# A cross-attention and feed-forward stack on one core: who does the early work of the prologue, and in which order

## Chip, cores and metric

The kernel runs on one core of a Trainium2 chip. The metric is the device time of one execution in microseconds (us), as the median of several runs.

## What is computed

Four blocks work on `x` of 8 x 128 x 128 (batch, position, feature), each adding to it:

```python
x = x + _L0_xattn_ref(ctx, ctx, _layernorm(x), mask, after_mask, ...)
x = x + _L0_ffn_ref(_layernorm(x), ...)
x = x + _L1_xattn_ref(_layernorm(x), ctx, ctx, ...)
x = x + _L1_ffn_ref(_layernorm(x), ...)
```

The change lies in the first block, cross attention of 16 heads of 8 features with a relative-position term and a mask:

```python
q = (queries @ Wq + bq).reshape(N, Q, H, D)      # queries: the normalised x
k = (keys @ Wk + bk).reshape(N, K, H, D)         # keys: the context
energy = jnp.einsum('nqhd,nkhd->nhqk', q, k)
energy = energy + jnp.einsum('nqhd,qkhd->nhqk', q, rel)
energy = jnp.where(mask == 0, jnp.float32(-1e+20), energy)
attn = jax.nn.softmax(energy / jnp.sqrt(jnp.float32(D)), axis=3)
```

The second block is a feed-forward with fake quantisation, the third a second cross attention, the fourth two layers of local attention with rotary tables and a gated feed-forward.

## The kernel before

The whole problem lives on chip: features or positions on 128 partitions, the 1024 (batch, position) columns along the free axis. Each engine has one hand-written instruction list, and the engines wait for one another on named semaphores; nothing reorders them.

**Prologue.** SyncE starts eight loads in a row: `X`, `const`, `ctxT`, `w_x` (first attention's weights), the integer mask into `OT` (called `maskT`), then three more weight loads. VectorE normalises `X` into `Y` row block by row block (`norm`, L743), makes constants, and splits the relative-position table `w_x[A_REL]` into two bf16 parts `relA` and `relB` (`split_stationary`, L759 to L767). TensorE projects the keys of head group 0 (`project`, L256) as soon as `ctxT` and `w_x` are there, then turns the eight blocks of `Y` (`transpose_norm`, L250), then projects queries 0, keys 1, queries 1 and the values. ScalarE moves the projections from PSUM with the bias (`take_projection`, L1192 for a bf16 copy where one is asked for, L1193 for the float32 one into `full`) and the turned rows into `YT` (`take_norm`, L1198). VectorE then splits keys 0 into `stA` and `stB` (`split_stationary`: float32 minus its bf16 copy, a cast, a subtraction, two half copies) and queries 0 into three bf16 terms in `part` (`split_moving`: steps 0 to 4, L783 to L791; step 0 is the cast of the float32 rows, step 2 that of the rest).

**Chunk loop.** The scores of the first attention come in 32 chunks of 8 queries of all batches, 16 for each head group. TensorE's `score_chunk(c)` (49 matmuls, L244) needs ring slot `c` and, in its first matmul, the penalties `pen_b`; `turn_chunk` (L340) and `shift_chunk` follow for earlier chunks, and from chunk 10 on `weigh_values` (L362) as well. VectorE, for each `c`, reduces the turned scores to their maximum (L916) and builds ring slot `c + 3` with three multiplications (`set_ring`, L805). Behind that stands extra work in some chunks: the values at `c = 2`, the five steps of splitting queries 1 into `part1` at `c = 3..7`, the five steps of splitting keys 1 at `c = 8..12`. ScalarE copies each chunk's scores into `St` (L1227) and takes the exponential (L1233).

**GpSimd.** Its list is short: the mask penalties (`pen_b` = -2^66 where the mask is 0, L1444), the output bias of the first attention added to `X` (`add_bias(0)`, L1441), six small products that make the rotary tables `tabs` (L1454, L1456; first read by `rotate` in the fourth block), the bias of the second attention (`add_bias(1)`), two memsets, and six additions in the fourth block.

Of the kernel before, what the change touches and what calls it, by code (L numbers as in the profile page):

```python
# [17 lines left out]
ALU = mybir.AluOpType  # L18
ACT = mybir.ActivationFunctionType
AX = mybir.AxisListType  # L20

P = 128
NB = 8
T = NB * P
# [67 lines left out]
def build(nc, x_d, ctxT_d, maskT_d, const_d, l0_d, ffn0_d, l1_d, f_d, out_d):  # L92
    with ExitStack() as stack:
# [146 lines left out]
        def _(pe):  # L240
# [52 lines left out]
                i.then_inc(sem("wo_ps"), 1)  # L293


            pe.wait_ge(sem("ctx_in"), 16)
            pe.wait_ge(sem("l0_in"), 16)
            project(w_x, A_WK, ctxT, 0, 0)
            pe.wait_ge(sem("const_in"), 16)
            transpose_norm(0)  # L300
            pe.wait_ge(sem("yT"), 2)
            project(w_x, A_WQ, YT, 0, 1)
            project(w_x, A_WK, ctxT, 1, 2)
# [405 lines left out]
        def _(dve):  # L709
# [69 lines left out]
            def split_moving_step(f, g, k):  # L779

                p = (part, part1)[g][:, :, :]
                if k == 0:
                    step(v.tensor_copy(p[:, 0, :], f))  # L783
                elif k == 1:
                    step(v.tensor_tensor(rest[:, :], f, p[:, 0, :], ALU.subtract))
                elif k == 2:
                    step(v.tensor_copy(p[:, 1, :], rest[:, :]))
                elif k == 3:
                    step(v.tensor_tensor(p[:, 2, :], rest[:, :], p[:, 1, :], ALU.subtract))
                else:  # L790
                    step(v.tensor_copy(p[0:64, 2, :], p[0:64, 0, :]))  # L791

            def split_moving(f, g=0):

                for k in range(5):
                    split_moving_step(f, g, k)
                    settle()

# [71 lines left out]
            def quantise_weight(k):  # L870

                if k == 0:
# [26 lines left out]
            dve.wait_ge(sem("l0_in"), 16)  # L899
            split_stationary(w_x[:, A_REL:A_REL + 512], relA[:, :, :].rearrange("p g j -> p (g j)"),  # L900
                             relB[:, :, :].rearrange("p g j -> p (g j)"), 512)
            dve.wait_ge(sem("proj"), 1)
            dve.wait_ge(sem("st_set"), 1)
            split_stationary(full[:, 0, :], stA[:, 0, :], stB[:, 0, :], T)
# [5 lines left out]
            for c in range(G * NCH):  # L910
# [13 lines left out]
                    set_ring(c + RING - 1)  # L924
                if c == 2:
                    take_values(0)
                if 3 <= c < 8:
                    if c == 3:
                        dve.wait_ge(sem("proj"), 4)
                    settle()  # L930
                    split_moving_step(full[:, 3, :], 1, c - 3)
                if 8 <= c < 13:
                    settle()
                    split_stationary_step(full[:, 1, :], stA[:, 1, :], stB[:, 1, :], T, c - 8)
                if c == NCH:
                    step(v.memset(V1[:, :, :, D:D + 1], 1.0))
                if c == NCH + 1:
# [228 lines left out]
        def _(act):  # L1166
# [42 lines left out]


            norm_root(0)
            act.wait_ge(sem("l0_in"), 16)
            take_projection(0, w_x, 0, 0, A_BQK + 2, stA[:, 0, :])
            take_norm(0)
            take_projection(1, w_x, 2, 2, A_BQK)
            take_projection(2, w_x, 1, 4, A_BQK + 3, stA[:, 1, :])
            take_projection(3, w_x, 3, 2, A_BQK + 1)
            pt = PT[:, :].rearrange("p (h n q) -> p h n q", h=HG, n=NB)
            for i in range(G * NCH + 2):
                if i == 8:  # L1220
                    act.wait_ge(sem("ffn0_in"), 16)
                    a(clipe[:, :], w_f0[:, Q_CLIP:Q_CLIP + 2], ACT.Exp, scale=-1.0).then_inc(sem("clip_exp"), 1)
                if i < G * NCH:
                    act.wait_ge(sem("scores"), i + 1)
                    if i >= 2:
                        act.wait_ge(sem("turned"), i - 1)
                    a(St[:, i % 2, :], ps[:, i % 4, :], ACT.Copy).then_inc(sem("st_copied"), 1)  # L1227
                if i >= 2:
                    c, q = i - 2, (i - 2) % NCH * QC
                    act.wait_ge(sem("shifted"), c + 1)  # L1230
                    if c >= NCH and c % (NCH // 2) == 0:
                        act.wait_ge(sem("o_ps"), 2 * (c // (NCH // 2)) - 2)
                    a(pt[:, :, :, q:q + QC], ps[:, c % 4, :].rearrange("p (n q h) -> p h n q", q=QC, n=NB),  # L1233
                      ACT.Exp, scale=SOFT).then_inc(sem("expd"), 1)
            take_projection(4, w_x1, 0, 0, B_BQK + 1)
            take_output(0, 0)
            act.wait_ge(sem("wqT_ps"), 1)
# [196 lines left out]
        def _(pool):  # L1434
# [4 lines left out]
            def add_bias(k, bo, y):  # L1439
                pool.wait_ge(sem("y"), y)  # L1440
                g_.tensor_tensor(X[:, :, :], X[:, :, :], row(bo), ALU.add).then_inc(sem("bias_added"), 1)  # L1441

            pool.wait_ge(sem("mask_in"), 16)
            g_.tensor_scalar(pen_b[:, :, :].rearrange("p n q -> p (n q)"), maskT, 0, MASKED,  # L1444
                             ALU.is_equal, ALU.mult).then_inc(sem("penalties"), 1)
            pool.wait_ge(sem("l0_in"), 16)
            add_bias(0, w_x[:, A_BO:A_BO + P], NB)

            pool.wait_ge(sem("f_in"), 32)
            pool.wait_ge(sem("const_in"), 16)  # L1450
            rot = const[:, C_ROT:C_ROT + 256].rearrange("p (s c j) -> p c s j", s=2, c=2)
            for l in range(2):
                sc = w_f[:, l, F_SC:F_SC + P].rearrange("p (s j) -> p s j", s=2)
                g_.tensor_tensor(tabs[:, l, 0, :, :], rot[:, 0], sc, ALU.mult).then_inc(sem("pool_steps"), 1)  # L1454
                for k in (0, 32):
                    i = g_.tensor_tensor(tabs[:, l, 1, :, k:k + 32], rot[:, 1, :, k:k + 32], sc[:, :, 32 - k:64 - k], ALU.mult)  # L1456
                    i.then_inc(sem("tables") if l == 1 and k == 32 else sem("pool_steps"), 1)
            pool.wait_ge(sem("l1_in"), 16)
            add_bias(1, w_x1[:, B_BO:B_BO + P], 3 * NB)

            pool.wait_ge(sem("bias_added"), 2)
            g_.memset(hT[64:128, :, 0:1], 0.0).then_inc(sem("h_zeroed"), 1)
            pool.wait_ge(sem("h_zeroed"), 1)
            pool.wait_ge(sem("scores1"), G * NB)
            g_.memset(VL[:, :, :, LD:LD + 1], 1.0).then_inc(sem("local_zeroed"), 1)
            bias_row = lambda t: t.rearrange("p (o e) -> p o e", o=1).to_broadcast([P, 4, P])
# [46 lines left out]
```

## Time and profile before

| what | us |
|---|---|
| median of 2 runs | 538.38 (536.81 to 539.95) |
| the profiled execution, its own time | 539.22 |
| its span, first to last instruction | 537.4 |
| TensorE busy / VectorE busy / ScalarE busy / GpSimd busy | 432.0 / 380.0 / 219.7 / 21.6 |
| first matmul of the chunk loop starts at | 28.17 |

Start times count from the first instruction. 1.8 us of the execution's own time lie outside the span. Busy shares are averages over stages that have different limits, so a stage is read from its own rows.

### The profile page before, as it was taken

The numbers are of one execution on the slowest core, as the hardware profiler recorded it, in microseconds if no ns is written. First come the engines' busy times: TensorE is split into PE (matmuls) and PEld (weight loads), VectorE is DVE, ScalarE is ACT, GpSimd is POOL, SyncE is SP. The second block draws the span as 40 slices with busy tenths as digits, with TensorE's granted clock in tenths as the row PEclk, the third lists the DMA queues.
The fourth block names the chain that finished last, engine by engine and source line by source line (L and its number), as shares of the span: only waits on it lengthen the run. The fifth ranks groups of instructions, "written<-read, shape, count | busy, mean of one in ns | idle before, by whom it ended". The sixth has DMA issues, their size and how long they took to land.

```text
span 537.4 us, 10458 instructions
## 1 busy us (share of the span) xinstructions
PE 432.0 (80%) x4396; PEld 329.4 (61%) x4397; DVE 380.0 (71%) x746; ACT 219.7 (41%) x376; POOL 21.6 (4%) x21
## 2 busy tenths in 40 slices
PE   3687899999965367998995799978875798996756
PEld 1377899999851225886763567656633566775543
DVE  6989987777778866666666688883267587886332
ACT  1423333332224515544533454446344345543521
POOL 2600000000000010000000000000000000001010
PEclk9989999999975559989978899999899999998978
DMA  8300010000000000000000000000000000000000
GB/s 342 160 2 2 2 32 4 3 2 2 2 2 0 0 1 0 1 2 0 1 1 0 0 1 2 1 1 1 0 1 1 0 1 2 1 0 2 0 21 20
DMA packets 1630, 8.31 MB, mean 15 GB/s; under 512 B 176, under 2 KB 176, under 8 KB 1328
## 3 DMA queue, kind: packets, MB, share of 16 engines
q1 hardware_dynamic: 1584, 7.65, 3.7%
q8 instruction: 35, 0.57, 0.4%
q14 instruction: 11, 0.09, 0.0%
HBM read 7.12 MB, written 0.52 MB: 14 GB/s over the span
## 4 chain that ended last, share of the span: by engine, by line
PE 61%; DVE 25%; ACT 8%; issue 5%; DMA 1%; DVEq 0%; ACTq 0%
PE ps L244 15%; PE ps L514 8%; PE ps L362 6%; PE ps L586 5%; PE ps L495 4%; PE ps L622 4%; PE ps L468 4%; PE ps L566 3%; DVE blk L805 3%; PE ps L576 3%; PE ps L340 2%; PE ps L482 2%; PE ps L631 2%; ACT blk L1312 1%; DVE PT L1034 1%
## 5 line engine op out<-in xcount | busy, mean ns | idle before, releaser
L1227 ACT ACTIVATE St<-ps 128x512 f32<-128x512 f32 x32 | 19.1, 598 | 74.5 <-PE ps L244 74.5
L514 PE MATMUL ps<-w_f,full 128*128 128x512 f32 x96 | 47.9, 637 | 1.3 <-ACT full L1280 1.3
L1056 DVE TENSOR_TENSOR blk<-ps,tabs 128x1024 f32<-128x1024 f32 x16 | 19.6, 1224 | 35.3 <-ACT blk L1287 35.3
L362 PE MATMUL ps<-V,PT 128*64 128x9 f32 (+1 forms) x640 | 35.5, 195 | 0.0
L362 PEld LDWEIGHTS ps<-V,PT 128*64 128x64 f32 (+1 forms) x640 | 33.1, 130 | 2.9 <-issue 0.3
L495 PEld LDWEIGHTS ps<-part,PT 128*128 128x128 f32 x256 | 31.1, 199 | 5.8 <-ACT PT L1365 3.3
L916 DVE TENSOR_REDUCE mneg<-ps 128x4 bf16<-128x512 f32 x32 | 22.0, 686 | 15.7 <-PE ps L340 15.6
L514 PEld LDWEIGHTS ps<-w_f,full 128*128 128x128 f32 x96 | 19.7, 209 | 21.4 <-issue 18.4
L1030 DVE TENSOR_REDUCE m<-ps 128x8 f32<-128x1024 f32 x16 | 19.5, 1220 | 17.4 <-PE ps L468 17.4
L495 PE MATMUL ps<-part,PT 128*128 128x9 f32 x256 | 31.6, 260 | 0.1
L586 PE MATMUL ps<-blk,PT 128*128 128x65 f32 x256 | 31.6, 276 | 0.0
L586 PEld LDWEIGHTS ps<-blk,PT 128*128 128x128 f32 x256 | 30.0, 192 | 2.4 <-issue 1.0
L805 DVE TENSOR_TENSOR blk<-blk,const 128x512 bf16<-128x512 bf16 x48 | 30.2, 683 | 0.0
L805 DVE TENSOR_TENSOR blk<-part,const 128x512 bf16<-128x512 bf16 x48 | 30.0, 679 | 0.1
L244 PEld LDWEIGHTS ps<-blk,stA 128*128 128x128 bf16 x512 | 26.7, 100 | 4.1 <-issue 0.6
L1356 ACT ACTIVATE PT<-PT 128x1024 f32<-128x1024 f32 x16 | 16.9, 1056 | 29.4 <-DVE PT L1034 29.4
L576 PE MATMUL ps<-const,PT 128*128 128x128 f32 x128 | 17.9, 285 | 12.7 <-ACT blk L1312 12.7
L1287 ACT ACTIVATE blk<-ps 128x1024 f32<-128x1024 f32 x16 | 16.4, 1024 | 27.3 <-PE ps L514 27.3
L1319 ACT ACTIVATE PT<-ps 128x1024 f32<-128x1024 f32 x16 | 16.4, 1023 | 27.3 <-PE ps L244 27.3
L244 PE MATMUL ps<-blk,stA 128*128 128x64 bf16 x512 | 27.5, 195 | 0.0
L244 PE MATMUL ps<-blk,relA 128*128 128x64 bf16 x512 | 27.3, 195 | 0.0
L622 PE MATMUL ps<-YT,w_f 128*128 128x512 f32 (+1 forms) x48 | 25.0, 658 | 2.7 <-ACT YT L1339 2.7
(213 smaller groups left out, 994.6 us busy)
## 6 DMA issues: line engine op xcount, KB each, us to landing
w_f<-f_dram SPq DMA_DIRECT2D x2, 1689.0 KB, 13.6
w_x<-l_dram SPq DMA_DIRECT2D x1, 774.0 KB, 6.7
w_f<-ffn_dram SPq DMA_DIRECT2D x1, 561.0 KB, 8.2
X<-x_dram SPq DMA_DIRECT2D x1, 512.0 KB, 3.7
ctxT<-ctxT_dram SPq DMA_DIRECT2D x1, 512.0 KB, 4.9
OT<-maskT_dram SPq DMA_DIRECT2D x1, 512.0 KB, 7.5
out_dram<-Z SPq DMA_DIRECT2D x2, 256.0 KB, 2.0
rest<-l_dram SPq DMA_DIRECT2D x1, 385.0 KB, 4.7
```

The lines of the kernel that those rows point to most:

```text
L244: return mm(out, l, r, start=start, stop=False, skip_group_check=True)
L362: i = mm(o[:, n % 4, h, :], pt[:, h, n, q:q + r], V[:, n, HG * g + h, :], start=(n % 4 == 0 and h == 0), stop=True, skip_group_check=True)
L468: i = mm(ps[:, 2 * g + c, :].rearrange("p (h k) -> p h k", h=4), full[r:r + 64, 2, P * n:P * (n + 1)], kblk[r:r + 64, 4 * c:4 * c + 4, n, ...
L495: i = mm(o[:, n % 2, HG * g + h, :], P1[:, u % 2, P * h:P * (h + 1)], V1[:, n, HG * g + h, :], start=(u % 4 == 0 and h == 0), stop=True, s ...
L514: i = mm(ps[:, c, :], hT[:, n, :], W[:, F_QKV + 512 * c:F_QKV + 512 * (c + 1)], start=True, stop=True)
L576: i = tr(ps[:, 5 + c, P * j:P * (j + 1)], S1[:, n % 2, P * (4 * c + j):P * (4 * c + j + 1)], ident)
L586: i = mm(ps[:, 5 + h // 4, 65 * (h % 4):65 * (h % 4 + 1)], P1[:, n % 2, P * h:P * (h + 1)], VL[:, n % 3, s, :], start=(h % 4 == 0), stop=T ...
L622: i = mm(ps[0:r, unit_banks[u][m], :], W[:, F_W1 + HID * m + P * t:F_W1 + HID * m + P * t + r], YT[:, 512 * c:512 * (c + 1)], start=True, ...
L805: i = v.tensor_tensor(ring[:, c % RING, b, :, :, :], src.to_broadcast([P, NB, QC, HG]), keep.to_broadcast([P, NB, QC, HG]), ALU.mult)
L916: v.tensor_reduce(mneg[:, c % 2, :], ps[:, 4 + c % 2, :].rearrange("p (j k) -> p j k", j=4), AX.X, ALU.max).then_inc(sem("chunk_max"), 1)
L1030: step(v.tensor_reduce(m1[:, u % 2, :], s, AX.X, ALU.max))
L1056: step(v.tensor_tensor(heads(R[:, n % 2, :]), u, tab[:, 0].to_broadcast([P, 2, LH, LD]), ALU.mult))
```

## The change

GpSimd's mask penalties go to VectorE, between the split of the relative-position table and the split of keys 0. GpSimd's first bias addition now waits for the scores of chunk 11 (`scores` at 12), and the six table products stand behind the second bias and a memset, and wait for the first two score groups of the second attention. TensorE turns the normalised rows ahead of the key projection, and ScalarE takes them first. Step 0 of both `split_moving` calls becomes a second ScalarE pass over the query projection (as keys have it already). Two float32-to-bf16 casts inside the chunk loop (step 2 of queries 1, step 1 of keys 1) go to ScalarE, at its turns 5 and 8, with a semaphore each way (`rest1`, `cast1`), and VectorE's extra steps are gathered in other chunks.

```diff
@@ tensor
+            pe.wait_ge(sem("const_in"), 16)
+            transpose_norm(0)
             pe.wait_ge(sem("ctx_in"), 16)
             pe.wait_ge(sem("l0_in"), 16)
             project(w_x, A_WK, ctxT, 0, 0)
-            pe.wait_ge(sem("const_in"), 16)
-            transpose_norm(0)
             pe.wait_ge(sem("yT"), 2)
@@ vector
-                if k == 0:
-                    step(v.tensor_copy(p[:, 0, :], f))
...
-                for k in range(5):
+                for k in range(1, 5):
...
+            dve.wait_ge(sem("mask_in"), 16)
+            v.tensor_scalar(pen_b[:, :, :].rearrange("p n q -> p (n q)"), maskT, 0, MASKED,
+                            ALU.is_equal, ALU.mult).then_inc(sem("penalties"), 1)
             dve.wait_ge(sem("proj"), 1)
...
-                if 3 <= c < 8:
-                    if c == 3:
-                        dve.wait_ge(sem("proj"), 4)
+                if c == 3:
+                    dve.wait_ge(sem("proj"), 4)
+                    v.tensor_tensor(rest[:, :], full[:, 3, :], part1[:, 0, :], ALU.subtract).then_inc(sem("rest1"), 1)
+                if c == 5:
+                    dve.wait_ge(sem("cast1"), 1)
+                    split_moving_step(full[:, 3, :], 1, 3)
+                if c == 6:
                     settle()
-                    split_moving_step(full[:, 3, :], 1, c - 3)
-                if 8 <= c < 13:
+                    split_moving_step(full[:, 3, :], 1, 4)
+                    v.tensor_tensor(rest[:, :], full[:, 1, :], stA[:, 1, :], ALU.subtract).then_inc(sem("rest1"), 1)
+                if c == 8:
+                    dve.wait_ge(sem("cast1"), 2)
+                    split_stationary_step(full[:, 1, :], stA[:, 1, :], stB[:, 1, :], T, 2)
+                if c == 9:
                     settle()
-                    split_stationary_step(full[:, 1, :], stA[:, 1, :], stB[:, 1, :], T, c - 8)
+                    split_stationary_step(full[:, 1, :], stA[:, 1, :], stB[:, 1, :], T, 3)
+                    settle()
+                    split_stationary_step(full[:, 1, :], stA[:, 1, :], stB[:, 1, :], T, 4)
@@ scalar
             norm_root(0)
+            take_norm(0)
             act.wait_ge(sem("l0_in"), 16)
             take_projection(0, w_x, 0, 0, A_BQK + 2, stA[:, 0, :])
-            take_norm(0)
-            take_projection(1, w_x, 2, 2, A_BQK)
+            take_projection(1, w_x, 2, 2, A_BQK, part[:, 0, :])
             take_projection(2, w_x, 1, 4, A_BQK + 3, stA[:, 1, :])
-            take_projection(3, w_x, 3, 2, A_BQK + 1)
+            take_projection(3, w_x, 3, 2, A_BQK + 1, part1[:, 0, :])
...
+                if i == 5:
+                    act.wait_ge(sem("rest1"), 1)
+                    a(part1[:, 1, :], rest[:, :], ACT.Copy).then_inc(sem("cast1"), 1)
+                if i == 8:
+                    act.wait_ge(sem("rest1"), 2)
+                    a(left_b, rest[:, :], ACT.Copy).then_inc(sem("cast1"), 1)
@@ gpsimd
-            pool.wait_ge(sem("mask_in"), 16)
-            g_.tensor_scalar(pen_b[:, :, :].rearrange("p n q -> p (n q)"), maskT, 0, MASKED,
-                             ALU.is_equal, ALU.mult).then_inc(sem("penalties"), 1)
-            pool.wait_ge(sem("l0_in"), 16)
+            pool.wait_ge(sem("scores"), 12)
             add_bias(0, w_x[:, A_BO:A_BO + P], NB)
 
+            pool.wait_ge(sem("l1_in"), 16)
+            add_bias(1, w_x1[:, B_BO:B_BO + P], 3 * NB)
...
+            pool.wait_ge(sem("scores1"), 2)
             pool.wait_ge(sem("f_in"), 32)
```

On ScalarE, ahead of the chunk loop, this stands in a row before (`stA` and `part` are the bf16 copies, `full` the float32 rows, `YT` the turned normalised rows):

```order
L1181 ACTIVATE r<-lnv 128x8
L1192 ACTIVATE stA<-ps,w_x 128x1024
L1193 ACTIVATE full<-ps,w_x 128x1024
L1198 ACTIVATE YT<-ps 128x512 x2
L1193 ACTIVATE full<-ps,w_x 128x1024
L1192 ACTIVATE stA<-ps,w_x 128x1024
L1193 ACTIVATE full<-ps,w_x 128x1024 x2
```

and this now (`blk` is here the buffer that holds `part1`):

```order
L1192 ACTIVATE r<-lnv 128x8
L1209 ACTIVATE YT<-ps 128x512 x2
L1203 ACTIVATE stA<-ps,w_x 128x1024
L1204 ACTIVATE full<-ps,w_x 128x1024
L1203 ACTIVATE part<-ps,w_x 128x1024
L1204 ACTIVATE full<-ps,w_x 128x1024
L1203 ACTIVATE stA<-ps,w_x 128x1024
L1204 ACTIVATE full<-ps,w_x 128x1024
L1203 ACTIVATE blk<-ps,w_x 128x1024
L1204 ACTIVATE full<-ps,w_x 128x1024
```

The turned rows have moved to the front, and the two query projections are read twice.

On VectorE, from the reduction of chunk 3 on, this stands in the chunk loop before (`mneg` is the maximum, `blk<-part` a ring slot, the other `blk` and `rest` rows are the split of queries 1):

```order
L916 TENSOR_REDUCE mneg<-ps 128x4
L805 TENSOR_TENSOR blk<-part,const 128x512 x3
L783 CAST blk<-full 128x1024
L916 TENSOR_REDUCE mneg<-ps 128x4
L805 TENSOR_TENSOR blk<-part,const 128x512 x3
L785 TENSOR_TENSOR rest<-full,blk 128x1024
L916 TENSOR_REDUCE mneg<-ps 128x4
L805 TENSOR_TENSOR blk<-part,const 128x512 x3
L787 CAST blk<-rest 128x1024
L916 TENSOR_REDUCE mneg<-ps 128x4
L805 TENSOR_TENSOR blk<-part,const 128x512 x3
L789 TENSOR_TENSOR blk<-rest,blk 128x1024
```

and this now, from chunk 3 to chunk 6 (two pairs of a reduction and a ring slot stand between):

```order
L930 TENSOR_TENSOR rest<-full,blk 128x1024
L917 TENSOR_REDUCE mneg<-ps 128x4
L803 TENSOR_TENSOR blk<-part,const 128x512 x3
L917 TENSOR_REDUCE mneg<-ps 128x4
L803 TENSOR_TENSOR blk<-part,const 128x512 x3
L787 TENSOR_TENSOR blk<-rest,blk 128x1024
L917 TENSOR_REDUCE mneg<-ps 128x4
L803 TENSOR_TENSOR blk<-part,const 128x512 x3
L789 COPY blk<-blk 64x1024
L937 TENSOR_TENSOR rest<-full,stA 128x1024
```

Both casts have left the list, chunk 4 has no extra work, and the first subtraction for keys 1 (L937) has come forward from chunk 8 to chunk 6.

## Rows read from the trace of the kernel before

**Rows 1.** Busy us (instructions) of TensorE, its loads, VectorE, ScalarE, GpSimd; clock; DMA.

```profile
40.00:60.00 20.00, 15.66 (x369) 14.03 (x366) 20.00 (x34) 7.40 (x14) 0.00 (x0) 1.00 0.01 2
60.00:110.00 50.00, 50.00 (x1049) 46.18 (x1048) 41.92 (x72) 17.79 (x30) 0.00 (x0) 1.00 0.04 11
```

**Rows 2.** The chain that ended last, start and duration, up to chunk 11.

```profile
8.18 2.14 DVE Y L743 x8
...
14.73 2.41 DVE relA L767
17.23 1.24 DVE rest L759
...
26.13 1.91 DVE blk L805 x3
28.17 5.20 PE ps L244 x98
...
58.05 1.77 PE ps L244 x49
...
61.55 1.72 PE ps L244 x49
```

**Rows 3.** Instructions in order of time, prologue; in brackets idle before and its releaser.

```profile
8.94 3.75 PE L256 MATMUL ps<-ctxT,w_x 128*128 128x512 f32 x4 [8.94 <-DMA w_x<-l_dram]
...
10.18 4.38 POOL L1444 TENSOR_SCALAR pen_b<-OT 128x1024 bf16<-128x1024 int32 x1 [9.74 <-DMA OT<-maskT_dram]
...
12.48 1.92 PE L250 MATMUL ps<-const,Y 128*128 128x128 f32 x8
...
12.79 1.11 ACT L1192 ACTIVATE stA<-ps,w_x 128x1024 bf16<-128x1024 f32 x1 [5.32 <-PE ps L256]
...
13.80 1.11 ACT L1193 ACTIVATE full<-ps,w_x 128x1024 f32<-128x1024 f32 x1
14.63 2.34 POOL L1441 TENSOR_TENSOR X<-X,w_x 128x1024 f32<-128x1024 f32 x1
...
15.94 1.98 PE L256 MATMUL ps<-YT,w_x 128*128 128x512 f32 x4 [1.54 <-ACT YT L1198]
...
21.19 1.95 PE L262 MATMUL ps<-w_x,ctxT 128*128 128x128 f32 x16
...
21.57 0.69 DVE L783 CAST part<-full 128x1024 bf16<-128x1024 f32 x1
22.29 1.36 DVE L785 TENSOR_TENSOR rest<-full,part 128x1024 f32<-128x1024 f32 x1
```

**Rows 4.** VectorE in order of time, extra work inside the chunk loop.

```profile
47.75 1.21 DVE L785 TENSOR_TENSOR rest<-full,blk 128x1024 f32<-128x1024 f32 x1
...
57.83 0.41 DVE L791 COPY blk<-blk 64x1024 bf16<-64x1024 bf16 x1
```

**Rows 5.** Stretches around the first chunk; columns as in rows 1.

```profile
24.00:26.00 2.00, 0.00 (x0) 0.00 (x0) 1.93 (x3) 0.00 (x0) 0.56 (x1) 0.82 0.00 0
26.00:28.00 2.00, 0.00 (x0) 0.00 (x0) 1.97 (x5) 0.00 (x0) 0.00 (x0) 0.50 0.00 0
32.00:33.00 1.00, 1.00 (x38) 1.00 (x35) 0.00 (x0) 0.00 (x0) 0.00 (x0) 0.95 0.00 0
```

**Rows 6.** Table products by line in the prologue: count, busy us, mean ns, idle before.

```profile
L1456 POOL TENSOR_TENSOR tabs<-const,w_f 128x64 f32<-128x64 f32 x4 | 3.0, 758 | 0.0
...
L1454 POOL TENSOR_TENSOR tabs<-const,w_f 128x128 f32<-128x128 f32 x2 | 2.0, 1014 | 2.7 <-DMA w_f<-f_dram 2.7
```

**Rows 7.** Instructions in order of time, start of the second attention, GpSimd then VectorE.

```profile
198.31 2.34 POOL L1441 TENSOR_TENSOR X<-X,rest 128x1024 f32<-128x1024 f32 x1 [173.76 <-DVE Y L743]
...
199.72 1.22 DVE L1030 TENSOR_REDUCE m<-ps 128x8 f32<-128x1024 f32 x1 [1.54 <-PE ps L468]
200.97 1.22 DVE L1034 TENSOR_TENSOR PT<-ps,m 128x1024 f32<-128x1024 f32 x1
```

**Rows 8.** The chain that ended last, the first exponential of the second attention.

```profile
202.81 0.95 ACT PT L1356
```

More of the change, by code:

```diff
@@ L781, in split_moving_step @@
                 p = (part, part1)[g][:, :, :]
-                if k == 0:
-                    step(v.tensor_copy(p[:, 0, :], f))
-                elif k == 1:
+                if k == 1:
                     step(v.tensor_tensor(rest[:, :], f, p[:, 0, :], ALU.subtract))
@@ L1441, in add_bias @@
                 g_.tensor_tensor(X[:, :, :], X[:, :, :], row(bo), ALU.add).then_inc(sem("bias_added"), 1)
-            pool.wait_ge(sem("mask_in"), 16)
-            g_.tensor_scalar(pen_b[:, :, :].rearrange("p n q -> p (n q)"), maskT, 0, MASKED,
-                             ALU.is_equal, ALU.mult).then_inc(sem("penalties"), 1)
-            pool.wait_ge(sem("l0_in"), 16)
+            pool.wait_ge(sem("scores"), 12)
             add_bias(0, w_x[:, A_BO:A_BO + P], NB)
+            pool.wait_ge(sem("l1_in"), 16)
+            add_bias(1, w_x1[:, B_BO:B_BO + P], 3 * NB)
+            pool.wait_ge(sem("bias_added"), 2)
+            g_.memset(hT[64:128, :, 0:1], 0.0).then_inc(sem("h_zeroed"), 1)
+            pool.wait_ge(sem("h_zeroed"), 1)
+            pool.wait_ge(sem("scores1"), 2)
             pool.wait_ge(sem("f_in"), 32)
@@ L1457, in _ @@
                     i.then_inc(sem("tables") if l == 1 and k == 32 else sem("pool_steps"), 1)
[L1458 to L1463, printed above, removed]
             pool.wait_ge(sem("scores1"), G * NB)
```

## The prediction

> **What bounds the kernel now.** I read the chain that ended last first, up to chunk 11 of the first attention, because all edits but two lie there [rows 2]. The reader is to see one engine at a time: after the load of `X` the chain stays on VectorE until the first ring slot (26.13), goes through two score chunks on TensorE (28.17), returns to VectorE for the loop, and passes to TensorE at 58.05, chunk 10, where the weighing of the values joins. The busy times of two stretches say the same: from 40 to 60 VectorE is busy 20.00 of 20.00 us and TensorE 15.66, from 60 to 110 TensorE 50.00 of 50.00 and VectorE 41.92 [rows 1]. So a microsecond taken from VectorE counts only if it comes before the ring slot of chunk 10. Next I read the timeline of the prologue for what stretches VectorE's steps [rows 3]: GpSimd's bias addition runs from 14.63 to 16.97, and VectorE's copy of 64 x 512 at 14.73 takes 2.41 and ends at 17.14, 0.17 behind it [rows 2, 3]. The split of keys 0 starts only then (17.23), although ScalarE had the keys at 13.80 + 1.11 = 14.91.
>
> **The change, part by part.**
>
> *GpSimd out of the prologue, penalties to VectorE.* No GpSimd work is left beside VectorE before 60 us, so the copy loses its stall. Even with every other stall kept, the split of the tables then ends by 14.73 + 0.41 = 15.14, since a copy of 64 x 1024 takes 0.41 [rows 4]. The penalties on VectorE (1024 int32 to bf16) are in no row. I bound them by the cast of the same size, 0.69, and the slowest subtraction, 1.36 [rows 3], and take 0.69, the one-input form. The mask is there at 10.1 [rows 3]. VectorE is free at 16.5 at the latest, more likely by 15.
>
> *Turned rows first.* `Y` is written from 8.18 to 10.32, a block every 0.27 [rows 2]. A turn takes 1.92/8 = 0.24 [rows 3], so TensorE keeps up and ends near 10.6. The keys 0, which started at 8.94 before, start there: 1.66 later. They take 3.75 at the low pace; the queries, of the same shape, take 1.98 seven microseconds later [rows 3]. I take the low pace: turning starts only half a microsecond ahead of the old start, and the turns at 12.48 to 14.40 still ran at half the later pace. Keys 0 end at 14.35. ScalarE needs 2.22 behind that (end 12.69, keys at 14.91), so they are ready at 16.57, and behind VectorE's 15 to 16.5 this wait takes the place of the GpSimd stall. The split starts at 16.60 for 17.23: **-0.63**. Without the reordering the keys would still come at 14.91, so this edit by itself costs up to 1.6 us of what the first one frees.
>
> *Step 0 of queries 0 to ScalarE.* It falls out of VectorE's path: 22.29 - 21.57 = **-0.72** [rows 3]. Its cover: queries 0 end at 14.35 + 1.98 = 16.33, and ScalarE, free at 16.57, needs two passes (2.1), so 18.7. VectorE asks for them 4.34 behind 16.60 (17.23 to 21.57), at 20.9: 2.2 us of cover. Behind them on ScalarE are four more passes (keys 1, queries 1), done near 23; chunk 2, which needs them, comes after 31.
>
> *Subtraction without GpSimd beside it.* 1.36 becomes 1.21 [rows 3, 4]: **-0.15**.
>
> The first ring slot so starts 1.50 earlier, at 24.63, and the first score matmul at 26.67.
>
> *TensorE's clock at that point.* Before, TensorE is idle from 23.14 to 28.17, the granted clock falls within 24 to 26 (mean 0.82) to 0.50 (1.2 GHz), and is back within 32 to 33 (mean 0.95), at 32.1 [rows 3, 5]: 3.9 us of work at half pace. The new idle is 22.6 to 26.7 (keys 1 and queries 1 follow, the latter when ScalarE has freed their bank at 18.7; then the values, 1.95). I take the same fall and the same 3.9 us: **0**. If it does not fall, -1.95; if the low level lasts 7 us, as it may have in the prologue (8.94 to 15.94 [rows 3]), +1.55.
>
> *The loop.* Ahead of the ring slot of chunk 10 VectorE's extras (`c = 3..6`) were cast, subtraction, cast, subtraction: 2 x 0.69 + 2 x 1.21 = 3.80. Now they are three subtractions and the half copy, 3 x 1.21 + 0.41 = 4.04, because the first step for keys 1 has come forward: **+0.24**. The other removed cast and the later steps lie at `c >= 8`, where TensorE sets the pace: 0. ScalarE's two casts, about 1.1 each by its pass of the same size [rows 3], lie in its idle time, 12.6 of 20 us [rows 1], and VectorE uses them two chunks after it asks. Uncovered they would cost 1.1 each; behind them wait a `St` copy and an exponential, for which TensorE has a chunk of slack.
>
> *GpSimd's first bias addition.* Now beside chunk 12: 2.34 us [rows 3], three ring slots of lead, TensorE the bound: 0, bounds 0 and 2.34. *The tables.* 3.0 + 2.0 = 5.0 us [rows 6], now from about 200: nobody reads them before the fourth block; bounds 0 and 5.0, taken at 0 (the reduction at 199.72 took its usual 1.22 beside GpSimd's addition [rows 7]).
>
> **Sum.** -0.63 - 0.72 - 0.15 + 0.24 = -1.26. The profiled execution's 539.22 (span 537.4 and 1.8 outside it) becomes 537.96. It lies 0.84 above the median, so the median goes from 538.38 to **537.1**.
>
> **Rivals.**
>
> A, *keys 0 at the full pace.* For it: TensorE is now busy without a gap from 8.45. Against it: between 8.94 and 14.40 it was busy without one too, and slow to the end. Keys 0 end at 10.6 + 1.98 = 12.6 and are ready at 14.8; VectorE, free between that and 16.5, starts around 15.5, 1.1 earlier than in the sum: 536.0.
>
> B, *the low clock lasts longer.* Two score chunks start on TensorE earlier but run longer. At 5.5 to 7 us of low clock it gives back 0.8 to 1.55: 537.9 to 538.7. For it: the length is not the same in the two stretches that show it. Against it: that in the prologue holds an idle time.
>
> C, *the bias addition stalls the ring.* In the prologue one copy stood until GpSimd's addition had ended [rows 2, 3]. If ring slots do so near chunk 12, VectorE loses up to 2.34. A chunk there takes 61.55 - 58.05 = 3.50 [rows 2], so 60 to 110 holds 14.3 chunks, and VectorE's 41.92 us [rows 1] are 2.9 in each. At least 0.6 is absorbed in the chunk, and up to 1.7 shows if the lead is gone: 538.8. Against it: the lead of three slots. The Trainium skill bears on this (SBUF — State Buffer, "Who interferes with whom"): a VectorE instruction with two SBUF inputs contends with a GpSimd instruction that reads SBUF, and the loser blocks for all of it. By that rule ring slots, with two SBUF inputs, stall there, and the time would be 538.8 without the lead and 537.1 with it.
>
> D, *the tables stall the second attention: slower.* Place: VectorE's first pairs (L1030, L1034), whose results ScalarE's exponential takes. L1034 ended at 202.19, the exponential began at 202.81 [rows 7, 8]: 0.62 of cover. If the 5.0 us of products hold VectorE up entirely, 4.4 us go on the path: 537.1 + 4.4 = 541.5. It decides from a stall of 0.62 + 1.26 = 1.9 us on. Against it: the reduction beside GpSimd's 2.34 us addition was not stretched [rows 7]; for it: no row shows L1034 beside GpSimd. The same section of the Trainium skill says that a VectorE instruction with at most one SBUF input, outside its two-port modes, does not contend; both read PSUM and at most one SBUF tile, so by it the price is 0, and the trace agrees for the reduction.
>
> **How the numbers follow.** Forecast 0.48, A 0.22, B 0.18, C 0.05, D 0.04, others 0.03. The two runs of before lie 1.6 to each side of their median. A with 1.6 less gives 534.4; B's end and C with 1.6 more give 540.3 and 540.4; D is left out. The range is 534.4 to 540.4. 2% is 10.8 us, about what a measurement of this kernel can tell from no change; no case comes near it, so within 2% gets 0.97, faster by over 2% 0.02, slower by over 2% 0.01.
>
> **What would show it.** In the new profile: no VectorE copy above 0.6 us before 60; the penalties under 1.4; keys 0 starting near 10.6 and taking 3.75 (about 2 is A); the split of keys 0 at 16.6 behind ScalarE, not behind VectorE's own list; the first ring slot at 24.6, the first score at 26.7; the clock back 3.9 us later (B if over 5); the score matmuls of chunk 10 at 56.8; the reductions near chunk 12 and L1030 and L1034 at 200 to 206 with their old durations (C, D). The prediction is wrong if chunk 10 starts later than 58.05, or if more than 2 us change behind it.

## The result and the profile after

The changed kernel is not faster: ratio to the kernel before 1.0089 (95% interval 1.0060 to 1.0119), medians of all runs 547.36 (43 runs) and 546.98 (42 runs). Executions of both kernels differ by up to 20 us (single ones by far more) with TensorE's mean granted clock, and the ratio takes of each kernel the executions within 1.5% of its fastest, up to 544.8 us for the kernel before and 547.8 for the changed one; with 544.8 for both it would be 1.0056. The first profile of the changed kernel belongs to an execution of 633.56 us at a mean clock of 0.677, so the rows below are from a third run of it (545.84 us, span 544.0, clock 0.899).

Where executions have the same mean clock, the two kernels are close: at 0.914 the changed kernel takes 539.8 (median of 5 executions) and the kernel before 539.3 (of 17). The mean does not say where the low stretches lie, so it is a rough scale: the fastest executions, 539.69 at 0.914 and 536.74 at 0.920, are 3 us apart, and apart from one of 2261.41 us no execution of the changed kernel goes above 0.914. So there are two questions: why the prologue's gain of nearly 2 us is not there at equal clock, and why the changed kernel more often runs at a lower one.

The prologue of the changed kernel in order of time, to be held against [rows 3] (in brackets idle time and its releaser):

```profile
8.64 2.18 PE L250 MATMUL ps<-const,Y 128*128 128x128 f32 x8 [8.64 <-DVE Y L743]
...
10.61 3.62 PE L256 MATMUL ps<-ctxT,w_x 128*128 128x512 f32 x4
...
13.30 0.29 DVE L767 COPY relA<-O 64x512 bf16<-64x512 bf16 x1
13.62 0.69 DVE L901 TENSOR_SCALAR pen_b<-OT 128x1024 bf16<-128x1024 int32 x1
14.02 2.27 PE L256 MATMUL ps<-YT,w_x 128*128 128x512 f32 x4
...
15.34 1.11 ACT L1204 ACTIVATE full<-ps,w_x 128x1024 f32<-128x1024 f32 x1
...
16.48 1.23 DVE L759 TENSOR_TENSOR rest<-full,stA 128x1024 f32<-128x1024 f32 x1 [2.17 <-ACT full L1204]
...
20.72 1.23 DVE L783 TENSOR_TENSOR rest<-full,part 128x1024 f32<-128x1024 f32 x1
...
26.46 0.58 PE L244 MATMUL ps<-pen_b,ident_b 128*128 128x512 bf16 x1 [4.18 <-DVE blk L803]
```

The copy that took 2.41 takes 0.29, the penalties 0.69, and VectorE then waits 2.17 us for ScalarE's keys (15.34 + 1.11 = 16.45). The first score comes at 26.46 for 28.17.

The chunk loop, as the chain that ended last shows it (start, duration; [rows 2]):

```profile
24.42 1.91 DVE blk L803 x3
26.32 0.14 issue
26.46 5.85 PE ps L244 x98
...
61.25 1.81 DVE blk L803 x3
63.09 2.49 DVE stB L765
...
66.78 0.48 DVE blk L803
...
68.82 2.66 PE ps L244 x49
71.48 0.91 PE ps L340 x4
...
73.86 1.72 PE ps L244 x49
```

In the kernel before the chain passes to TensorE at chunk 10 and stays there. Here it is still on VectorE at 66.78: a half copy for keys 1 (L765) takes 2.49 us, the ring slot of chunk 13 is built behind it, and the score matmuls of chunk 13, which would follow chunk 12 by 3.45, start at 68.82 and run at less than full pace. GpSimd's list and VectorE's at that place:

```profile
62.56 2.71 POOL L1458 TENSOR_TENSOR X<-X,w_x 128x1024 f32<-128x1024 f32 x1 [62.12 <-PE ps L244]
```

```profile
63.09 2.48 DVE L765 COPY stB<-stA 64x1024 bf16<-64x1024 bf16 x1
65.60 0.42 DVE L767 COPY stA<-O 64x1024 bf16<-64x1024 bf16 x1
```

The copy starts 0.53 behind the moved bias addition and ends at 65.57, 0.30 behind the addition's end at 65.27. The next copy, free of it, takes 0.42. ScalarE's copies of the scores give the pace of the chunks, here chunks 10 to 14:

```profile
59.07 0.61 ACT L1238 ACTIVATE St<-ps 128x512 f32<-128x512 f32 x1 [2.30 <-PE ps L244]
62.52 0.60 ACT L1238 ACTIVATE St<-ps 128x512 f32<-128x512 f32 x1 [2.15 <-PE ps L244]
65.96 0.60 ACT L1238 ACTIVATE St<-ps 128x512 f32<-128x512 f32 x1 [2.15 <-PE ps L244]
71.52 0.60 ACT L1238 ACTIVATE St<-ps 128x512 f32<-128x512 f32 x1 [3.68 <-PE ps L244]
75.62 0.60 ACT L1238 ACTIVATE St<-ps 128x512 f32<-128x512 f32 x1 [2.17 <-PE ps L244]
```

In the kernel before these start at 59.87, 63.31, 66.75, 70.20 and 73.64. The changed kernel is 0.80 ahead at chunk 10 and 1.98 behind at chunk 14: 2.78 us go between chunks 12 and 14. Of these 1.24 are TensorE's wait for VectorE, at its end for the ring slot (the scores of chunk 13 start at 68.82, where 64.13 + 3.45 = 67.58 was due). The rest, about 1.5, is a low stretch of the clock that follows: the scores of chunk 13 take 2.66 instead of 1.72, and chunk 14 comes 4.10 behind instead of 3.44.

The prediction counted on three ring slots of lead. In the kernel before, TensorE still waits 1.07 us for its slot at chunk 10, and in the changed one 1.40, so the lead begins at nothing there and has to grow afterwards:

```profile
58.05 0.38 PE L244 MATMUL ps<-pen_b,ident_b 128*128 128x512 bf16 x1 [1.07 <-DVE blk L805]
```

```profile
57.26 0.38 PE L244 MATMUL ps<-pen_b,ident_b 128*128 128x512 bf16 x1 [1.40 <-DVE blk L803]
...
68.82 0.38 PE L244 MATMUL ps<-pen_b,ident_b 128*128 128x512 bf16 x1 [0.59 <-DVE blk L803]
```

Last, the clock around the first chunk, around chunk 13 and in the second attention (columns as in [rows 1], the clock is the third number from the end):

```profile
24.00:26.00 2.00, 0.00 (x0) 0.00 (x0) 1.97 (x4) 0.00 (x0) 0.00 (x0) 0.76 0.00 0
26.00:28.00 2.00, 1.54 (x23) 1.30 (x24) 2.00 (x4) 0.00 (x0) 0.00 (x0) 0.50 0.00 0
31.00:32.00 1.00, 1.00 (x25) 1.00 (x23) 0.00 (x0) 0.00 (x0) 0.00 (x0) 0.58 0.00 0
...
70.00:72.00 2.00, 2.00 (x32) 2.00 (x30) 1.08 (x2) 0.48 (x1) 0.00 (x0) 0.50 0.03 8
...
200.00:230.00 30.00, 26.33 (x140) 17.18 (x137) 16.71 (x17) 12.38 (x18) 4.35 (x8) 0.79 0.00 1
```

The low level (0.50, 1.2 GHz) ends at 31.8, near where it ended before [rows 5], so it now lies over more of the first chunks: 98 score matmuls take 5.85 for 5.20. From 200 to 230 the mean is 0.79, where the kernel before had 1.00, and the stretch from the first reduction of the second attention to the first rotary product takes 72.03 us (202.36 to 274.39) for 67.96. The span is 6.6 longer: 2.0 by chunk 14, 0.7 up to 202.36, 4.1 in that stretch, and -0.1 behind it.

### The profile page after: what moved, and what is told of

The parts are those of the page before. It is cut to its first block, busy times and chain, and to the rows that moved or that the text cites. A ratio compares the mean times of both kernels' runs of the same rounds, so it can differ in the third digit from the quotient of the medians.

```text
span 631.8 us, 10457 instructions
## 1 busy us (share of the span) xinstructions
PE 546.5 (86%) x4396; PEld 410.9 (65%) x4397; DVE 376.1 (60%) x743; ACT 228.1 (36%) x380; POOL 15.6 (2%) x20
## 4 chain that ended last, share of the span: by engine, by line
PE 74%; DVE 17%; ACT 5%; issue 3%; DMA 1%; DVEq 0%; ACTq 0%
PE ps L244 16%; PE ps L514 10%; PE ps L495 6%; PE ps L362 6%; PE ps L586 5%; PE ps L622 5%; PE ps L468 5%; PE ps L482 4%; PE ps L576 3%; PE ps L566 3%; PE ps L530 3%; PE ps L340 2%; PE ps L631 2%; DVE blk L803 2%; ACT blk L1329 1%
## 5 line engine op out<-in xcount | busy, mean ns | idle before, releaser
L514 PE MATMUL ps<-w_f,full 128*128 128x512 f32 x96 | 63.3, 816 | 1.3 <-ACT full L1297 1.3
L495 PEld LDWEIGHTS ps<-part,PT 128*128 128x128 f32 x256 | 45.5, 275 | 8.4 <-issue 8.4
L495 PE MATMUL ps<-part,PT 128*128 128x9 f32 x256 | 45.2, 315 | 0.0
L1041 DVE TENSOR_REDUCE m<-ps 128x8 f32<-128x1024 f32 x16 | 19.5, 1220 | 40.6 <-PE ps L468 40.6
L362 PEld LDWEIGHTS ps<-V,PT 128*64 128x64 f32 (+1 forms) x640 | 38.9, 147 | 3.9 <-issue 0.9
L586 PEld LDWEIGHTS ps<-blk,PT 128*128 128x128 f32 x256 | 36.9, 224 | 3.3 <-issue 2.6
L586 PE MATMUL ps<-blk,PT 128*128 128x65 f32 x256 | 38.4, 304 | 0.0
L622 PE MATMUL ps<-YT,w_f 128*128 128x512 f32 (+1 forms) x48 | 31.9, 813 | 2.6 <-ACT YT L1356 2.6
L244 PE MATMUL ps<-blk,relA 128*128 128x64 bf16 x512 | 33.2, 211 | 0.0
L244 PE MATMUL ps<-blk,relB 128*128 128x64 bf16 x256 | 32.0, 208 | 0.0
L244 PE MATMUL ps<-blk,stB 128*128 128x64 bf16 x256 | 31.6, 206 | 0.0
```

The source lines that it names most:

```text
L244: return mm(out, l, r, start=start, stop=False, skip_group_check=True)
L362: i = mm(o[:, n % 4, h, :], pt[:, h, n, q:q + r], V[:, n, HG * g + h, :], start=(n % 4 == 0 and h == 0), stop=True, skip_group_check=True)
L495: i = mm(o[:, n % 2, HG * g + h, :], P1[:, u % 2, P * h:P * (h + 1)], V1[:, n, HG * g + h, :], start=(u % 4 == 0 and h == 0), stop=True, s ...
L514: i = mm(ps[:, c, :], hT[:, n, :], W[:, F_QKV + 512 * c:F_QKV + 512 * (c + 1)], start=True, stop=True)
L586: i = mm(ps[:, 5 + h // 4, 65 * (h % 4):65 * (h % 4 + 1)], P1[:, n % 2, P * h:P * (h + 1)], VL[:, n % 3, s, :], start=(h % 4 == 0), stop=T ...
L622: i = mm(ps[0:r, unit_banks[u][m], :], W[:, F_W1 + HID * m + P * t:F_W1 + HID * m + P * t + r], YT[:, 512 * c:512 * (c + 1)], start=True, ...
```

## The experiments

Theory 1 at first was that the clock alone takes the gain; theory 2, that GpSimd's moved work has a fixed cost behind chunk 10.

**The changed kernel and the kernel before, unchanged.**

> The changed kernel once more, for a trace without the long low-clock stretch of the first one. Theory 1 (the prologue is shorter, and the granted clock takes the gain back): chunk 10's score matmuls start 1.5 to 2.5 us before 58.05, and the time goes with the mean granted clock: about 539.8 at a mean clock of 0.914, 542.8 at 0.902, 547.5 at 0.897. Theory 2 (a fixed cost behind chunk 10, by GpSimd's moved work): from chunk 10 to the end it is 2 us or more longer than before at the same mean clock.

> The kernel before, as a run of its own, for its granted clock in every run and the noise of the comparison. Both theories: ratio 1.00 within 0.3%. Theory 1: its times fall in groups that follow the mean granted clock, 539 at 0.914 and about 547 where the mean is 0.02 lower, so at equal clock it lies within 1.5 us of the changed kernel. Theory 2: at equal clock it is 2 to 3 us faster than the changed kernel.

The changed kernel: 544.76 to 556.02 over six executions, clocks 0.883 to 0.902, ratio 1.0128 (1.0044 to 1.0211); the copy at `c = 9` took 2.47, chunk 10 came 0.74 early (1.5 to 2.5 expected), and chunk 14 came 2.03 late. The kernel before: ratio 0.9995 (0.9978 to 1.0011), 537.1 to 548.99. Its own profile had a mean clock of 0.76 from 200 to 230 and took 75.15 us for the stretch that takes 67.96 at 1.00. So the low stretch there is not made by the change's code. At 0.914 the two kernels lie 0.5 apart, as theory 1 had it and not 2 to 3 as theory 2 had; by the chunks, theory 2's cost is there (2.76 between chunks 12 and 14). Both had a part.

**GpSimd alone.** The kernel before with the penalties on VectorE and GpSimd's new order, nothing else:

```diff
+            dve.wait_ge(sem("mask_in"), 16)
+            v.tensor_scalar(pen_b[:, :, :].rearrange("p n q -> p (n q)"), maskT, 0, MASKED,
+                            ALU.is_equal, ALU.mult).then_inc(sem("penalties"), 1)
...
+            pool.wait_ge(sem("scores"), 12)
             add_bias(0, w_x[:, A_BO:A_BO + P], NB)
```

> The kernel before with only the mask penalties on VectorE and GpSimd's new order. Theory 1: the first ring slot starts 1.9 to 2.5 us earlier (keys ready at 14.9, no stalled copy), chunk 10 as much earlier; time 536.5 at the clock of before. Theory 2: chunk 10 earlier, but 2 us or more longer behind it: 538 to 540.

Ratio 0.9956 (0.9932 to 0.9980): faster, by 0.4%. First ring slot at 24.53 (1.60 earlier, 1.9 to 2.5 expected), so GpSimd's removal alone is worth 1.60 of the changed kernel's 1.71. What held it back is in the timeline of this kernel, VectorE ahead of the queries:

```profile
18.40 0.42 DVE L767 COPY stA<-O 64x1024 bf16<-64x1024 bf16 x1
...
20.10 0.70 DVE L783 CAST part<-full 128x1024 bf16<-128x1024 f32 x1 [1.28 <-ACT full L1196]
```

With the keys first, VectorE has its keys at 14.69 but then waits 1.28 us for the queries. The clock stays at 1.00 through the first chunks here (98 score matmuls in 3.51, chunk 10 3.29 earlier than in the kernel before); the values come later (22.64), and the scores follow 1.99 us behind them. The low level lies under the queries instead (0.57 from 16 to 18, 0.58 from 18 to 20; they take 3.23 for 1.98). Beside chunk 12 one set of ring multiplications took 3.46 instead of 1.88, and 0.6 us were lost there, not 2.8: the half copies lie at `c = 11` and `12` in this kernel.

**Keys first again.** The changed kernel with the projection of keys 0 ahead of the turned rows on TensorE and ScalarE:

```diff
-            pe.wait_ge(sem("const_in"), 16)
-            transpose_norm(0)
             pe.wait_ge(sem("ctx_in"), 16)
             pe.wait_ge(sem("l0_in"), 16)
             project(w_x, A_WK, ctxT, 0, 0)
+            pe.wait_ge(sem("const_in"), 16)
+            transpose_norm(0)
...
-            take_norm(0)
             act.wait_ge(sem("l0_in"), 16)
             take_projection(0, w_x, 0, 0, A_BQK + 2, stA[:, 0, :])
+            take_norm(0)
```

> The changed kernel with the keys projected ahead of the turned rows again, everything else changed. Theory 1: the keys are ready at 14.9 and the first ring slot starts about 0.6 us earlier than with the new order at the low pace, or no earlier if the new order lets the keys run at the full pace; time within 1 us of the changed kernel at equal clock. Theory 2: the same time as the changed kernel, since the cost lies with GpSimd.

Ratio 0.9996 (0.9944 to 1.0048). First ring slot at 24.81, 0.4 later than with the turned rows first, where I expected it 0.6 earlier: the queries' two ScalarE passes (18.95 to 21.08) are then on the path. The clock did not fall before the first score (3.51 again), so chunk 10 is 1.95 ahead of the changed kernel's profile all the same (57.12 for 59.07). In seven profiles whose code is that of the changed kernel up to there, chunk 10 comes at 57.21 to 59.13: TensorE is idle for 4.1 to 4.2 us ahead of the first score in each, and the 98 score matmuls take 4.96 to 5.94. In the four profiles with the keys first and GpSimd out of the prologue (this one, GpSimd alone, and two versions further below) it is idle for 1.96 to 2.44, and they take 3.50 or 3.51. So the order is nearly neutral for the first ring slot, but not behind it.

The copy at `c = 9` took 2.47 here too, and the clock was at 1.00 beside and behind chunk 13. There the stall cost 1.21 us and no more: chunk 13 follows chunk 12 by 4.66, and chunk 14 by the usual 3.45.

```profile
64.01 0.60 ACT L1238 ACTIVATE St<-ps 128x512 f32<-128x512 f32 x1 [2.15 <-PE ps L244]
68.67 0.60 ACT L1238 ACTIVATE St<-ps 128x512 f32<-128x512 f32 x1 [2.80 <-PE ps L244]
72.12 0.60 ACT L1238 ACTIVATE St<-ps 128x512 f32<-128x512 f32 x1 [2.15 <-PE ps L244]
```

**The bias addition elsewhere, the copies elsewhere.** Theory C is rival C of the prediction with the copies as what is blocked.

```diff
-            pool.wait_ge(sem("scores"), 12)
+            pool.wait_ge(sem("scores"), 19)
```

> The changed kernel with GpSimd's first bias addition beside chunk 19 instead of chunk 12, where VectorE has no copies left. Theory C (the addition blocks VectorE's half copies for keys 1, which now lie at c = 9, and the ring slots behind them come late): the copy takes 0.42 instead of 2.47, chunk 13 starts 3.45 behind chunk 12, about 2.8 us are saved by chunk 21, and at equal granted clock the time is 2 to 3 us below the changed kernel (about 537 at 0.914). Rival (the clock alone): the copy is short but the time stays on the line of the changed kernel, 539.8 at 0.914.

> The changed kernel with the first bias addition beside chunk 19, again, for the share of its low-clock runs. Theory C+: 537 to 538 at 0.914 to 0.917, over 60% of the runs there; within 1 us of e11. Rival: as many low runs as the changed kernel.

```diff
-                if c == 9:
+                if c in (11, 12):
                     settle()
-                    split_stationary_step(full[:, 1, :], stA[:, 1, :], stB[:, 1, :], T, 3)
-                    settle()
-                    split_stationary_step(full[:, 1, :], stA[:, 1, :], stB[:, 1, :], T, 4)
+                    split_stationary_step(full[:, 1, :], stA[:, 1, :], stB[:, 1, :], T, c - 8)
```

> The changed kernel with the half copies for keys 1 at c = 11 and 12, as before, and the bias addition still beside chunk 12. Theory C with the copies as what is blocked: both copies take 0.42, one ring slot takes up to 3.5, and chunk 13 comes 0.6 us late instead of 2.0 to 2.8. If the ring slots alone made the loss, chunk 13 comes as late as in the changed kernel.

> The changed kernel with the half copies at c = 11 and 12 again, timed. Theory C+: 537 to 539 at 0.911 and above, over 60% of the runs there. Rival: the same level, with the share of low runs of the changed kernel.

> The changed kernel a third time, beside the versions without the stall on the same chip. Theory C+: the stalled copy costs 2 to 3 us at equal clock, and the later stages fall more often into long low-clock stretches between 200 and 240 because of it: at most 40% of its runs at a mean clock of 0.908 or more, median 4 us or more above e11 and e12. Rival: the low stretches come by chance to every version alike, and the median lies 2 to 3 us above e11 and e12 with like shares of low runs.

With the addition at chunk 19 (second run) the copies are short, and chunk 13 follows chunk 12 by 3.44. Its ring slot, built from 63.63 on, is ready at 65.53, 0.95 before TensorE takes it at 66.48; that is all the lead there is:

```profile
62.00 0.42 DVE L765 COPY stB<-stA 64x1024 bf16<-64x1024 bf16 x1
62.45 0.42 DVE L767 COPY stA<-O 64x1024 bf16<-64x1024 bf16 x1
...
63.63 1.90 DVE L803 TENSOR_TENSOR blk<-part,const 128x512 bf16<-128x512 bf16 x3
```

```profile
66.48 0.39 PE L244 MATMUL ps<-pen_b,ident_b 128*128 128x512 bf16 x1
```

```profile
64.87 0.60 ACT L1238 ACTIVATE St<-ps 128x512 f32<-128x512 f32 x1 [2.15 <-PE ps L244]
68.31 0.60 ACT L1238 ACTIVATE St<-ps 128x512 f32<-128x512 f32 x1 [2.15 <-PE ps L244]
```

With the copies at `c = 11` and `12` and the addition still at chunk 12 (second run) ring slots are blocked instead:

```profile
61.90 3.44 DVE L803 TENSOR_TENSOR blk<-part,const 128x512 bf16<-128x512 bf16 x3
...
67.77 0.42 DVE L765 COPY stB<-stA 64x1024 bf16<-64x1024 bf16 x1
...
70.88 0.42 DVE L767 COPY stA<-O 64x1024 bf16<-64x1024 bf16 x1
```

```profile
60.87 2.71 POOL L1456 TENSOR_TENSOR X<-X,w_x 128x1024 f32<-128x1024 f32 x1 [60.43 <-PE ps L244]
```

The slot loses 1.56 us, and the chunks keep their pace (64.27, 67.71, 71.16), even better than expected: with no copies in front of it the slot starts earlier, and it is ready at 65.34 for 65.88. So its lead without the stall would be 2.10, which covers the 1.56; the 0.95 behind the two copies does not cover the 2.06 that the stalled copy loses. The times: late addition 537.76 and 537.98 (ratios 0.9984, 0.9957 to 1.0011, and 0.9989, 0.9972 to 1.0007), later copies 537.63 (0.9980, 0.9963 to 0.9998), the changed kernel beside them 546.01 (1.0092, 1.0046 to 1.0138). At a mean clock of 0.914 the late addition takes 538.0, the changed kernel 539.8: 1.8 us, a little less than the 2 to 3 expected. By the chunks the late addition regains 2.77 (12 to 14 in 6.89 for 9.66). Its profile is 1.09 ahead at chunk 10 already, before either addition runs; that part is the clock under the first scores (4.96 for 5.85).

**GpSimd alone with the late addition.**

> The kernel before with the penalties on VectorE and GpSimd's new order, the first bias addition beside chunk 19. Theory C: ring slot 12's 3.46 us go back to 1.88 and 0.6 us are saved against the version with chunk 12: 536.3 at a mean clock of 0.920, ratio 0.994 to 0.996. Rival: no difference from it.

Median 536.59, ratio 0.9966 (0.9940 to 0.9992), 536.56 at 0.920: no better than the version with chunk 12 (536.92 at 0.920), within the noise. In the trace the expected 0.6 is there: the ring slots are back at 1.88, and chunks 12 to 14 take 6.89 instead of 7.50.

**Holding the values back, to keep the clock.**

```diff
             project(w_x, A_WQ, YT, 1, 1)
+            pe.wait_ge(sem("mid0"), 1)
             values(0)
```

> As e6_bias_late, and TensorE holds the value projection back until VectorE has cast the rest of queries 0 (near 21.8), so that its idle time ahead of the first scores is about 2.6 us instead of 4.1. Theory B (the idle time lets the granted clock fall, and it stays low through the first two chunks): the clock stays at 1.00 from 24 to 34, the first 98 score matmuls take 3.5 us instead of 5.9, and chunk 10 starts 2.4 us earlier than in the changed kernel; time 2 us below e6_bias_late where that one has the low stretch. Rival: the clock falls anyway, no difference.

The expectation failed. The values ran from 22.67, the idle time ahead of the first score shrank to 1.27, and the clock fell all the same, while TensorE worked:

```profile
24.00:25.00 1.00, 1.00 (x7) 0.84 (x5) 0.96 (x3) 0.00 (x0) 0.00 (x0) 0.58 0.00 0
30.00:31.00 1.00, 1.00 (x24) 1.00 (x22) 0.00 (x0) 0.18 (x1) 0.00 (x0) 0.51 0.00 0
```

The idle time ahead of the values (2.23) was now the one in front of the fall. 98 score matmuls took 5.48 (4.96 in the late addition's profile), and the median was 539.00 for its 537.76; ratio 1.0009 (0.9966 to 1.0052).

**The loop's casts on VectorE again.** As the late addition, with the split steps one a chunk at `c = 4..12` and no ScalarE casts in the loop:

```diff
-                    v.tensor_tensor(rest[:, :], full[:, 3, :], part1[:, 0, :], ALU.subtract).then_inc(sem("rest1"), 1)
...
+                if 4 <= c < 8:
+                    settle()
+                    split_moving_step(full[:, 3, :], 1, c - 3)
+                if 8 <= c < 13:
...
-                if i == 5:
-                    act.wait_ge(sem("rest1"), 1)
-                    a(part1[:, 1, :], rest[:, :], ACT.Copy).then_inc(sem("cast1"), 1)
```

> The version with the late bias addition, and in the chunk loop the split steps on VectorE again, one a chunk, at c = 4..12 (no ScalarE casts in the loop; step 0 stays with ScalarE). VectorE's extras ahead of ring slot 10 are then two subtractions and a cast, 3.11 us, instead of 4.04. Theory (the loop's cast moves cost the path): from the first reduction to the score of chunk 10 it is 0.7 to 1.2 us shorter than in e12, time 0.5 to 1.2 us lower at equal clock. Rival (ScalarE's casts free the path): as long or longer.

From the first reduction to chunk 10's `St` copy it takes 25.39 (32.58 to 57.97); the changed kernel takes 26.25, the late addition 26.25, the kernel before 25.99. So moving the two casts to ScalarE and the subtraction forward costs the path 0.86 against simply dropping step 0. Three executions at 0.914 to 0.917 take 535.9 to 536.2; at 0.917 that is some 1.3 below the late addition (537.1 to 537.6). The other nine lie at 0.885 to 0.905, and the median is 542.19 (ratio 1.0020, 0.9966 to 1.0075).

**The delay without GpSimd.** The late addition with six more half copies at `c = 9`, and with four copies of 1024 columns ahead of the split of keys 0:

```diff
+                    for _ in range(6):
+                        step(v.tensor_copy(stA[64:128, 1, :], left_b[64:128, 0:T]))
+                        settle()
```

> The version with the bias addition beside chunk 19, and six repeated half copies (0.46 each, 2.8 us) on VectorE at c = 9, so that chunk 13 is late as in the changed kernel, with no GpSimd work beside it. Theory (the late chunk 13 makes the loss, whatever delays it): chunk 13 starts 5.0 to 5.6 us behind chunk 12, the times are those of the changed kernel (539.8 at 0.914, under 40% of the runs at 0.908 or more). Rival (it takes GpSimd's port): the times and shares of e12.

> The version with the late bias addition, and four copies of 1024 float32 columns (0.7 to 1.2 us each) on VectorE ahead of the split of keys 0: everything behind comes 2.8 to 4.8 us later and there is no gap at chunk 13. If lateness as such brings the low stretch at 200 to 240: under 40% of the runs at 0.908 or more. If the gap at chunk 13 brings it: over 60% there, at 540 to 542.

With the six copies (2.72 us) chunk 13 comes 5.37 behind chunk 12 (64.10 to 69.47), and the times are 539.6 to 543.2, 540.2 at 0.914: the level of the changed kernel. The clock stays at 1.00 behind chunk 13 here (chunk 14 follows by 3.45), so the 1.93 that chunk 13 is late are all wait: a delay of VectorE at this place costs time whatever makes it, and GpSimd is only what brings it about. But all six executions lie at 0.908 or more, and with the delay in the prologue (four copies in 2.88, the first ring slot at 26.18 for 24.42, where 2.8 to 4.8 later was expected) five of six, so lateness does not bring the low clock.

**What gained, together.** GpSimd alone with the late addition, and step 0 of queries 1 on ScalarE:

```diff
+            take_projection(3, w_x, 3, 2, A_BQK + 1, part1[:, 0, :])
...
+                if 4 <= c < 8:
+                    settle()
+                    split_moving_step(full[:, 3, :], 1, c - 3)
```

> The kernel before with the penalties on VectorE, GpSimd's work later with the bias addition beside chunk 19, and step 0 of queries 1 on ScalarE in the prologue, where nothing waits for it: chunk 10 comes 0.6 to 0.7 us earlier than in e7, time 535.9 at a mean clock of 0.920, ratio 0.993 to 0.996.

Ratio 0.9931 (0.9881 to 0.9982), 534.34 to 534.49 at 0.920, where the kernel before takes 536.9. Chunk 10's `St` copy starts at 56.33 (57.07 without this cast). Its three executions at 0.914 and 0.920 are the lowest of any version at these clocks; the other three lie at 0.893 to 0.896 (544.5 to 546.8). The interval is below 1, so it beats the kernel before, by 0.7%, but whether it is better than GpSimd alone is not shown: the interval overlaps with that of 0.9956.

## Why the prediction was wrong

**GpSimd out, penalties on VectorE: right.** VectorE was done at 14.31 (15 to 16.5 predicted), the penalties took the 0.69 chosen.

**Turned rows first, step 0, the subtraction: right in their times.** Keys 0 start at 10.61 (10.6) and take 3.62, which leaves no room for rival A; the split starts at 16.48 (16.60), the first score at 26.46 (26.67). What was wrong is their share. I credited the turned rows with nothing but a cost and step 0 with 0.72; GpSimd alone already gives 1.60 of the 1.71, because with the keys first VectorE waits for the queries. The two edits pay for each other and add 0.1 at the first ring slot. Behind it the clock under the first scores decides, and by chunk 10 the profile with GpSimd alone is 2.49 ahead of the changed kernel's (56.58 for 59.07).

**The clock, "the same 3.9 us: 0": mis-sized in this profile, not shown to be wrong on the whole.** It rose at the same time as before, not the same time after the first score: 5.4 us of low level, +0.65, just below the 5.5 us and 0.8 at which rival B begins. But the 98 score matmuls took 4.96 to 5.94 in seven profiles of the same code up to there, and 5.20 and 5.91 in two of the kernel before, so one pair of profiles does not size this term.

**The loop, +0.24: right.** 26.25 against 25.99 is +0.26.

**The bias addition, "three ring slots of lead, TensorE the bound: 0, bounds 0 and 2.34": this step failed.** It cost 2.78: 1.24 of wait for VectorE, and about 1.5 in a low stretch of the clock behind it, which puts it above its bound. With the keys first, at a clock of 1.00, the same stall cost 1.21. The lead was not three slots: VectorE sets the pace up to chunk 10, TensorE waits for its slot there, and without the stall slot 13 is ready 0.95 us ahead. The copy was held for 2.06.

Rival C named this addition as what would stall VectorE, at 0.05. I looked at the ring slots as what could be blocked and did not look at what the same change had moved to that place: the half copies for keys 1, from `c = 11` and `12` to `c = 9`, stood on VectorE just when GpSimd began, and ring slot 13 stood behind them. The prediction had the fact in its first paragraph, a half copy held up by this very addition in the prologue, and used it only as a stall that goes away. The Trainium skill (SBUF — State Buffer, "Who interferes with whom") says that copies in the two-port modes contend with GpSimd and that the one that comes second blocks until the other's instruction is done. The copy's 2.48 against 0.42, ended 0.30 behind the addition, agrees, and so do the ring slots' 3.44 against 1.88 with the clause on two SBUF inputs that the prediction cited: they lost 1.56 of the 1.68 us for which the addition still ran.

**The tables: right at 0.** L1041 and L1045 kept 1.22 and 1.23 beside them; they took 2.0 us, not 5.0.

The sum by chunk 14: -1.71 + 0.65 + 0.26 + 2.78 = 1.98, which is what this one trace shows. The forecast of -1.26 failed by the addition above all; the range failed for a second reason: it took two executions of the kernel before (536.81 and 539.95) for its spread, while 42 go from 536.71 to 550.82 apart from one.

**What stays open.** Leaving out those of 633.56 and 2261.41 us, the changed kernel has 12 of 60 executions at a mean clock of 0.908 or more, the kernel before 50 of 99, the late addition and the later copies 25 of 31, but the version with the loop's casts on VectorE, which has no stall either, 3 of 12, and the keys-first version, which has it, 5 of 12. A late chunk 13 alone did not bring low clocks, nor did a late prologue. What decides whether the stretch from 200 to 240 runs at the full level is not settled, nor is why the clock falls behind the late chunk 13 in both profiles of the changed kernel shown here, and not with the keys first or with the six copies.

## What to carry to other kernels

When a long GpSimd instruction is moved, list what the other engine has at the new place after the change, its short bf16 copies first: one of 0.42 us became 2.48 and delayed a ring slot that was due. Read the lead of a ring from the consumer's waits, not from its number of slots: three slots on paper were 0.95 us here. When several edits land together, price each against the others: an edit that removes one wait (GpSimd's) can leave a second (the queries) that hides the gain of a third. And where executions of one kernel differ by more than the change, take the clock of every execution before a range is given, and compare at equal clock, and stage by stage where the low stretches lie in different places.

## What the runs showed of the hardware

The same 1024 columns of the mask took 4.38 us on GpSimd beside VectorE's work [rows 3] and 0.69 on VectorE. The rotary products took 5.0 us on GpSimd beside VectorE's prologue [rows 6] and 2.0 beside the second attention (0.41, 0.56, 0.46, 0.60), where VectorE reads PSUM. With the values held back the granted clock fell while TensorE was at work (0.58 from 24 to 25), after 2.23 us of idle time that lay ahead of that work. Behind the late chunk 13 it was at the low level again (0.50 from 70 to 72, 1.2 GHz) in the changed kernel, and at 1.00 where six copies made chunk 13 late.
